# Recurrent attention and gated FFN: small weight loads moved from ScalarE's queue to SyncE's, and operand memsets moved behind two normalised pieces

### What is the reference?

```python
# x (4, 1024, 128); 16 heads of 8 lanes; mask is strictly lower triangular
xn  = layernorm(x)
qkv = einsum('bhce,ef->bhcf', heads(xn), Wqkv) + bqkv        # one 8x24 weight for all heads
att = softmax((q @ k.T / sqrt(8)) * mask)                    # masked scores are 0, not -inf
s   = (att @ v) @ Wr + br
x_dq = clip(xn / input_scale, -448, 448).astype(float8_e4m3fn) * input_scale
g   = silu(x_dq @ (weight_fp8 * weight_scale).T + bias)
out = x + s * g
```

### Which lines change?

SyncE issues the seven small loads (`bv`, `wf_raw`, `wsc`, `isc`, `bf_sb`, `wr_sb`, `br_sb`) after input group 0 and `wrep` and before input groups 1 to 3. ScalarE issues none of them. GpSimd's three operand memsets wait until VectorE has normalised eight blocks, that is pieces 0 and 1 (`PB * AHEAD` = 8).

```diff
@@ SyncE
             sp.dma_start(x_all[:, 0:CB, :], x_v[:, 0:CB, :]).then_inc(S["x_loaded0"], 16)
             sp.dma_start(wrep[:, :], ...).then_inc(S["wrep_loaded"], 16)
+            for dst, src in (
+                (bv[:, :], bqkv[2 * HE:].rearrange("(a b e) -> a b e", a=1, b=1).to_broadcast([P, H, HE])),
+                (wf_raw[:, :], wffn),
+                (wsc[:, :], wscale.rearrange("(a d) -> a d", a=1).to_broadcast([P, 1])),
+                (isc[:, :], iscale.rearrange("(a d) -> a d", a=1).to_broadcast([P, 1])),
+                (bf_sb[:, :], bffn.rearrange("(a d) -> a d", a=1).to_broadcast([P, D])),
+            ):
+                sp.dma_start(dst, src).then_inc(S["weights_loaded"], 16)
+            for dst, src in (
+                (wr_sb[:, :], wr),
+                (br_sb[:, :], br.rearrange("(a d) -> a d", a=1).to_broadcast([P, D])),
+            ):
+                sp.dma_start(dst, src).then_inc(S["wr_loaded"], 16)
             for b in range(1, B):
                 sp.dma_start(x_all[:, CB * b:CB * (b + 1), :], x_v[:, CB * b:CB * (b + 1), :])\
                     .then_inc(S[f"x_loaded{b}"], 16)
@@ ScalarE
             statistics(0)
-            for dst, src in (
...
-                act.dma_start(dst, src).then_inc(S["weights_loaded"], 16)
...
-                act.dma_start(dst, src).then_inc(S["wr_loaded"], 16)
             act.wait_ge(S["biases_loaded"], 32)
             run(act, do)
@@ GpSimd
             pool.wait_ge(S["wbd_ready"], 6)
+            pool.wait_ge(S["xn_ready"], PB * AHEAD)
             pool.memset(q_op[64:128, :, :, :].bitcast(F32), 0.0).then_inc(S["rows_set"], 1)
             pool.wait_ge(S["rows_set"], 1)
             pool.memset(k_op[64:128, :, :, :].bitcast(F32), 0.0).then_inc(S["rows_set"], 1)
```

### What did one profiled run look like?

One profiled execution on the slowest core, in us unless ns is written; L12 is line 12 of the kernel. 1 busy time (PEld: TensorE's weight loads), 2 busy tenths in 40 slices (PEclk: granted clock), 3 DMA queues, 4 the chain that ended last, 5 costly groups with the idle time before them and its releaser, 6 DMA issues.

```text
span 609.6 us, 14922 instructions
## 1 busy us (share of the span) xinstructions
PE 526.4 (86%) x4003; PEld 245.9 (40%) x4065; DVE 478.9 (79%) x856; ACT 455.6 (75%) x949; POOL 332.4 (55%) x692
## 2 busy tenths in 40 slices
PE   0437689999999998988989898998989899989994
PEld 0124343544354434444344343444344434443432
DVE  6579888889889788976889678878889697879513
ACT  0324279888988898776987788877987788787882
POOL 5422449545763676473863658454853646463641
PEclk9957589999999999997999899999999999999998
DMA  5068104211330215021420306002430302030001
GB/s 140 9 182 253 44 3 155 80 41 43 136 100 20 63 65 172 4 60 36 152 82 1 95 1 207 26 17 78 147 86 1 97 2 80 3 97 2 2 5 49
DMA packets 50862, 43.24 MB, mean 71 GB/s; under 512 B 4864, under 2 KB 50816, under 8 KB 50816
## 3 DMA queue, kind: packets, MB, share of 16 engines
q1 hardware_dynamic: 47600, 42.36, 23.2%
q10 hardware_dynamic: 3216, 0.33, 0.4%
HBM read 21.31 MB, written 20.97 MB: 69 GB/s over the span
## 4 chain that ended last, share of the span: by engine, by line
PE 57%; DVE 9%; issue 9%; ACT 7%; DMA 6%; POOL 6%; ACTq 3%; SPq 2%; POOLq 0%; DVEq 0%; another core or an unknown queue 0%
PE pv_ps L822 16%; PE s_ps L789 15%; PE st_ps L803 15%; DVE tops L1019 4%; DMA q_op<-top_t 4%; ACT probs L653 3%; PE mix_ps L719 3%; PE mix_ps L768 3%; PE mix_ps L731 2%; DMA split_dram<-qk_p 1%; ACTq L697 1%; ACTq L702 1%; DVE tops L1028 1%; ACT diag L628 1%; SPq L528 1%
## 5 line engine op out<-in xcount | busy, mean ns | idle before, releaser
L653 ACT ACTIVATE probs<-st_ps 128x512 f32<-128x512 f32 (+2 forms) x624 | 321.8, 569 | 87.1 <-PE st_ps L803 54.7
L1019 DVE TENSOR_REDUCE tops<-s_ps 128x1 f32<-128x512 f32 (+4 forms) x496 | 296.0, 633 | 67.7 <-PE s_ps L789 62.6
L789 PE MATMUL s_ps<-k_op,q_op 96*128 96x128 bf16 (+3 forms) x1152 | 233.9, 282 | 28.2 <-DVE tops L1019 14.7
L803 PE MATMUL st_ps<-q_op,k_op 128*128 128x512 bf16 (+3 forms) x706 | 204.7, 326 | 1.3 <-ACT probs L653 0.6
L1188 POOL TENSOR_SCALAR_AFFINE_SELECT probs<-probs 128x128 f32<-128x128 f32 (+2 forms) x368 | 124.5, 351 | 121.3 <-ACT probs L653 118.1
L822 PE MATMUL pv_ps<-probs,v_op 128*32 128x512 f32 (+3 forms) x1536 | 164.7, 501 | 0.9 <-POOL probs L1188 0.5
L803 PEld LDWEIGHTS st_ps<-q_op,k_op 128*128 128x128 bf16 x768 | 68.3, 98 | 150.2 <-ACT probs L653 101.4
L789 PEld LDWEIGHTS s_ps<-k_op,q_op 96*128 96x128 bf16 x1152 | 100.3, 100 | 63.1 <-DVE tops L1019 24.4
L628 ACT ACTIVATE diag<-s_ps 128x512 f32<-128x512 f32 x128 | 76.7, 599 | 15.1 <-PE s_ps L789 15.1
L1146 POOL TENSOR_SCALAR_AFFINE_SELECT diag<-diag 128x1024 f32<-128x1024 f32 x64 | 70.3, 1098 | 32.2 <-ACT diag L628 30.5
L1028 DVE TENSOR_REDUCE tops<-diag 128x8 f32<-128x1024 f32 x64 | 77.5, 1211 | 5.9 <-POOL diag L1146 5.4
(11 more groups left out here) (113 smaller groups left out, 424.7 us busy)
## 6 DMA issues: line engine op xcount, KB each, us to landing
split_dram<-qk_p SPq DMA_DIRECT2D x36, 384.0 KB, 3.4
q_op<-split_dram SPq DMA_DIRECT2D x32, 288.0 KB
k_op<-split_dram SPq DMA_DIRECT2D x32, 288.0 KB
x_all<-L_attn_x SPq DMA_DIRECT2D x4, 512.0 KB, 8.4
out<-y SPq DMA_DIRECT2D x8, 256.0 KB, 2.4
split_dram<-qk_p SPq DMA_DIRECT2D x6, 288.0 KB, 4.2
split_dram<-probs SPq DMA_DIRECT2D x6, 288.0 KB, 4.0
split_dram<-qk_p SPq DMA_DIRECT2D x6, 96.0 KB, 2.2
```

Source lines behind the costliest of these rows:

```text
L653: act.activation(probs[:, n % RING, 0:w], st_ps[:, n % STBANKS, 0:w], ACT.Exp, scale=SCALE)\
L789: mm = pe.matmul(s_ps[:, n % SBANKS, c * w:(c + 1) * w], q_op[0:MROW, par, h, P * i:P * (i + 1)], k_op[0:MROW, par, h, P * k0:P * (k0 + nk ...
L803: mm = pe.matmul(st_ps[:, n % STBANKS, c * nq:(c + 1) * nq], k_op[:, par, h, P * kb:P * (kb + 1)], q_op[:, par, h, q0:q0 + nq], start=True ...
L1019: dve.tensor_reduce(tops[:, half, i % 4, heads[0]:heads[-1] + 1, slot], s_ps[:, n % SBANKS, 0:len(heads) * nk * P].rearrange("p (h k) -> p ...
```

### How long did it take before?

| | |
|---|---|
| Time, median of 3 (lowest, highest) | 607.96 us (606.85, 611.6) |
| Span of the profiled execution | 609.6 us |
| TensorE matmul busy | 526.4 us, 86% |
| VectorE busy | 478.9 us, 79% |
| ScalarE busy | 455.6 us, 75% |
| GpSimd busy | 332.4 us, 55% |
| ScalarE's issue of the seven small loads | 7.92 to 22.98 us |
| SyncE's issue of input groups 1 to 3 | 2.06 to 7.90 us |
| VectorE's split subtractions for pieces 0 and 1 end | 35.31 us |
| First score matmul | 42.71 us |

### What did the forecast say?

The prediction took the kernel's start to be bound by a serial chain, with VectorE and TensorE running full from the first score matmul. It added that matmul's 9.5 us delay to 608 us for 617.5 us, range 610 to 624.

### What happened to the run time?

The kernel became slower, as forecast: 622.68 us (median of 4, 620.77 to 623.89) against 608.67 us (606.85 to 611.6) before, a ratio of 1.02 with a 95% interval of 1.014 to 1.026. (The time before has one execution more here than in the table further up.) The predicted 617.5 us was 5 us short; the range of 610 to 624 held it.

The account below looks back on a forecast made before the run.

Parts of the forecast that it names:

- ScalarE's 14.97 us wait with issuing goes away: At the kernel's start: ScalarE no longer issues seven loads before `xn_t`, so it could copy piece 0 at about 11 us.
- The small packets keep their pace in the new queue: SyncE's queue: small packets begin near 6 us, take 21 us or so, and blocks 1 to 3 land at about 28 to 33.
- Piece 1 is normalised about 3 us after group 1: VectorE, then GpSimd: piece 1 ready near 31.5 us, three memsets of 3.54 us each end near 42, first `low` 13 later.
- Some of the delay comes back: Between first `low` subtraction, about 13 us later, and first score matmul, some 9.5 us later, at about 52.5 us.
- slack of the upper operands: Before the first score matmul: upper operands had 3 us or so to spare, which would absorb part of the delay.
- less port sharing: After the memsets: GpSimd's later subtractions no longer share the time with VectorE's, returning some delay; no separate size given.
- the give-back: From first `low` subtraction to first score matmul: delay regained through operand slack and unshared subtractions, 3.5 us in the forecast.
- Nothing behind makes up for a late start: After the first score matmul: VectorE and TensorE run full, so its 9.5 us delay passes whole into the time.
- The way to the other side: Inputs not held up, memsets end by 29, chain 3 us earlier: about 605 us; chances 0.04 faster over 1%, 0.23 within 1%.

### Why was the prediction right, and where it was short?

The main cause: the bias load `bv` writes 64 KB as 2048 pieces of 32 bytes, and SyncE's queue now has them ahead of input groups 1 to 3. They moved at 106 packets a us, so `bv` landed 23.8 us after its issue, and VectorE idled 22.37 us until group 1 was there at 31.88 us. It is shown by two runs. With `bv` alone put behind the inputs, and the other six loads and the memset wait left as changed, the kernel took 602.76 us (ratio to before 0.992), not 622.68. With `bv` left in its place but filled from 128 rows of 512 bytes, it took 602.33 us. That the load was cut into 2048 pieces did it, not the seven loads, their 64 KB or their place by themselves. Number, size and source of the pieces changed together in that second run. A load of 128 pieces of 4 bytes from one address landed there in 4.3 us, so their number is the likely part of it, and the runs don't separate it further.

Point by point:

- *ScalarE's 14.97 us wait with issuing goes away.* Right: its copy of `xn_t` starts at 10.85 us instead of 23.09. It brings nothing here, since the whole chain has piece 1 and the later stages behind VectorE's measure of input group 1.
- *The small packets keep their pace in the new queue and hold up the inputs; groups land at 28 to 33 us.* Right: 106 packets a us in SyncE's queue, 900 in 8 us in ScalarE's before. `bv` was through at 25.9 us, near the 27 of the forecast (pieces that begin near 6 us and take 21). But the forecast put group 1 at 28.5, and it was there at 31.88: the loads between it and `bv` landed up to 30.2, and these 3.4 us were not in the sum.
- *Piece 1 is normalised about 3 us after group 1, near 31.5, and the memsets end near 42.* The steps between were right (2.7 us and 10.6 us measured), the start was 3.4 us late: piece 1 was ready at 34.55 and the memsets ended at 45.31. So the first `low` subtraction moved by 16.7 us, not 13.
- *Some of the delay comes back, through 3 us of slack of the upper operands and less port sharing: first score matmul near 52.5.* This step failed. It started at 57.77, 15.06 us later than before, where 9.5 were forecast (which would be 52.2). Of the 5.6 us between, 3.7 come from the later start of the first `low` subtraction. The rest is the give-back, 3.5 us in the forecast and 1.65 us measured: from the start of that subtraction to the end of VectorE's last split it took 6.63 us before and 4.98 us after. The first score matmul is preceded on TensorE by the weights and v of piece 0, and these come at the end of VectorE's chain of splits. VectorE reuses `qk_r`, so its third write to it waited 4.26 us for GpSimd's first `low` subtraction, which stood behind the memsets. From the end of the last split to the first score matmul it was 7.4 us before and 7.4 us after: so the slack of the upper operands gave nothing back. VectorE's first subtractions ran short (0.68 us) beside GpSimd's memsets, but this only let it reach the wait sooner.
- *Nothing behind makes up for a late start.* Right. The medians moved by 14.0 us. The distance even grew a little in the first steps of the loop, from 15.05 to 16.23 us by 103 us: the granted clock stood at 0.50 up to 100 us, and before it was at 1.00 from 85 us on. The two profiled spans differ by 9.4 us only because, in the execution profiled before, TensorE twice waited longer for a transfer (2.46 us against 0.32, 0.71 against 0.34) and the granted clock then fell to 0.50 and 0.58; these two places are worth 5.9 us, and without them it is 15.3.
- *The way to the other side: group 1 lands by 15 us and the time is 605 us or so.* It did not happen in the changed kernel, but it was a sound price: with whole rows group 1 was there at 12.40 us, and the kernel took 602.33 us, 0.8% under before.

The range held the time with 1.3 us to spare. Both misses, 3.4 us of late inputs and 1.9 us of give-back, went the same way, and the medians moved by 1 us less than the first score matmul, so part of the fit of the time is luck.

How the 15.06 us divide: with the loads moved but the memsets free to start at once, the first score matmul came at 53.96 us and the kernel took 619.34 us (ratio 1.019), so 11.25 us are the loads' and 3.81 the memset wait's. The memset wait with the loads left on ScalarE made no difference (ratio 1.000, interval 0.997 to 1.003): there the memsets were over 2.27 us (in another execution 10.87 us) before GpSimd had anything to subtract, since ScalarE issued loads until 20.1 us or later. With the loads moved nothing else holds GpSimd up, and 10.6 us of memsets stand between piece 1 and the first `low` subtraction. This isn't only a matter of a late group 1: with `bv` behind the inputs, or in whole rows, group 1 was there before 13 us and VectorE still waited 4.38 and 4.64 us for that subtraction.

The profile and the Trainium skill are read together here. The Trainium skill, "DMA: Bandwidth & Descriptors", section "Queues, rings and completion order", says that on each DMA engine descriptors are consumed in the order of the ring. The trace agrees: group 1, issued from 16.5 us on, was complete only at 31.88, after `bv` had landed at 25.9. The same page of the Trainium skill, section "Issuing engines are not separate DMA queues", says that starting DMAs from several engines only saves the sequencer's time to issue them. Here the issue of the seven loads took ScalarE's sequencer 15 us (7.92 to 22.98), and SyncE's 3.4 us (2.05 to 5.47) when `bv` came in whole rows. So this time is small or large by the pieces that stand ahead in the queue.

### What carries over to other kernels?

Before a small load is moved ahead of a large one in the same queue, count its pieces, not its bytes: here a broadcast in runs of 32 bytes moved at 106 pieces a us, and all that was issued behind it waited. If it must be in that queue, put it behind what is needed first; here that one line's place is worth 20 us. And a wait that only puts off side work (clearing tiles) is free only as long as something else holds up the consumer for longer. Here ScalarE's issues did. When the loads were moved away from ScalarE, that cover was gone, and 3.81 us of the 10.6 us of memsets came onto the chain.

### What did the runs show of the hardware that was not expected?

- The time to issue a DMA grows with the pieces ahead of it, as if the queue had no room: the issue of the three input groups took 5.84 us before, 13.73 us behind `bv`'s pieces and 4.87 us with whole rows; `wf_raw` right behind `bv`'s pieces took 4.45 to 8.49 us to issue in six profiled executions, against 0.43 us behind whole rows.
- A queue of 2048 pieces of 32 bytes kept DMA at 4.6% busy, three quarters of one engine of 16. Which engines held the pieces, the profile doesn't show.
- Pieces in ScalarE's queue may hold up SyncE's inputs too; this is not shown. With the loads on ScalarE and the memset wait, one execution had the last input group at 17.36 us and another at 31.38, with the first score matmul at 39.78 and 48.25. In the late one SyncE was still issuing (until 8.38 us) when ScalarE issued `bv` at 7.86; but so it was in the early one (8.23 and 8.00), so what decides it stays open. The kernel before, with the same loads on ScalarE, spread over 603.75 to 611.62 us in 23 of 24 executions, and the one with `bv` last over 600.5 to 603.5 us in 9. A race of the two queues doesn't explain this alone: with all seven loads on SyncE behind the inputs there is none, and ten executions spread over 600.58 to 606.85 us.
